# Attention heads on two halves of the array rows, scores and turned scores issued in turn

**Profiler page.** How to read it: one execution, slowest core, us unless ns; L and a number is a source line. 1 busy time by engine, 2 the same in 40 slices (tenths; PEclk the granted TensorE clock), 3 DMA queues, 4 the chain that set the end, 5 groups by cost and what they waited for, 6 DMA issues and landing times. The chain is left out here.

```text
span 372.8 us, 10307 instructions
## 1 busy us (share of the span) xinstructions
PE 293.6 (79%) x3079; PEld 238.7 (64%) x3079; DVE 258.3 (69%) x816; ACT 207.5 (56%) x521; POOL 157.4 (42%) x180
## 2 busy tenths in 40 slices
PE   1265798898979989899898999884309999999990
PEld 0235688666757767666675767452208988989890
DVE  6568553577787888889988898545504766767670
ACT  0451434386776866858676665750005676767650
POOL 8459510020160273452643707183821445445452
PEclk9985766599999999999999999995557999999996
DMA  5959986345654557476573620100253334333310
GB/s 117 282 197 231 196 286 175 67 163 152 178 158 115 177 135 185 155 180 183 157 204 115 166 71 21 51 29 31 86 166 93 83 85 111 98 97 89 94 37 0
DMA packets 64887, 48.62 MB, mean 130 GB/s; under 512 B 8433, under 2 KB 60062, under 8 KB 64848
## 3 DMA queue, kind: packets, MB, share of 16 engines
q1 hardware_dynamic: 56064, 38.22, 37.7%
q0 software_dynamic: 2864, 6.50, 5.1%
q10 hardware_dynamic: 5920, 3.43, 3.5%
HBM read 27.59 MB, written 21.06 MB: 130 GB/s over the span
## 5 line engine op out<-in xcount | busy, mean ns | idle before, releaser
L909 DVE TENSOR_REDUCE neg_max<-s_bank 128x4 f32<-128x512 f32 x128 | 86.7, 685 | 18.2 <-PE s_bank L1139 17.5
L566 ACT ACTIVATE e_ring<-st_bank 128x512 f32<-128x512 f32 x128 | 75.5, 598 | 32.7 <-PE st_bank L1129 26.3
L488 POOL DMA_INDIRECT out_dram<-xn,q_stack x40 | 39.4, 985 | 53.5 <-DVE xn L1018 46.9
L1139 PE MATMUL s_bank<-k_stack,q_stack 97*128 97x128 bf16 x512 | 52.1, 228 | 6.0 <-DMA k_stack<-mask_scr 3.9
L1129 PE MATMUL st_bank<-q_stack,k_stack 100*128 100x256 bf16 x256 | 49.4, 275 | 4.8 <-DVE b1T L781 1.8
L1139 PEld LDWEIGHTS s_bank<-k_stack,q_stack 97*128 97x128 bf16 x512 | 41.0, 103 | 12.1 <-DVE neg_max L909 4.0
L1287 PE MATMUL pv_bank<-w_stage 128*128 128x128 f32 x320 | 42.8, 277 | 1.0 <-DVE w_stage L993 1.0
L1108 PE MATMUL pv_bank<-e_ring,v_blk 128*32 128x128 f32 x1024 | 41.7, 281 | 0.0
L652 ACT ACTIVATE w_rawT<-w1T 128x512 f32 x40 | 25.2, 630 | 27.2 <-issue 21.5
L1287 PEld LDWEIGHTS pv_bank<-w_stage 128*128 128x128 f32 x320 | 39.0, 192 | 1.7 <-DVE w_stage L993 1.5
L457 POOL TENSOR_TENSOR q_parts<-q_rest,q_parts 128x512 bf16<-128x512 f32 x8 | 9.3, 1158 | 68.2 <-ACT q_parts L577 68.2
(11 more groups left out here) (175 smaller groups left out, 583.7 us busy)
## 6 DMA issues: line engine op xcount, KB each, us to landing
q_stack<-q_scr SPq DMA_DIRECT2D x32, 192.0 KB
k_stack<-k_scr SPq DMA_DIRECT2D x16, 384.0 KB
q_stack<-routed SPq DMA_DIRECT2D x40, 130.0 KB, 2.1
q_scr<-q_parts SPq DMA_DIRECT2D x8, 384.0 KB, 3.6
k_scr<-k_parts SPq DMA_DIRECT2D x8, 384.0 KB, 2.3
ctx_in<-in_ctx_dram SPq DMA_DIRECT2D x8, 256.0 KB, 3.3
w_stage<-in_L_ffn_W_dram SPq DMA_DIRECT2D x8, 256.0 KB, 5.3
q_scr<-q_parts SPq DMA_DIRECT2D x8, 256.0 KB, 3.7
```

The lines of the kernel that those rows point to most:

```text
L488: pool.indirect_dma_start(out=out_rows, out_offset=bass.IndirectOffsetOnAxis(ap=tile_in[q][:, TOKEN:TOKEN + 1].bitcast(I32), axis=0), in_= ...
L566: act.activation(e_ring[:, pos % 4], st_bank[:, pos % 2], ACT.Exp).then_inc(s["exp_done"], 1)
L909: dve.tensor_reduce(neg_max[:, (pos // 4) % 2, SG * (pos % 4):SG * (pos % 4 + 1)], s_bank[:, pos % 2], AX.X, ALU.max, negate=True).then_in ...
L1139: last = pe.matmul(s_bank[:, pos % 2, j, :], q_stack[(r + 1) % 2][0:KROWS, pr, j % 2, S * b:S * (b + 1)], k_stack[(r + 1) % 2][0:KROWS, pr ...
```

**Timings so far.**

- median of three runs: 370.14 us
- the profiled execution: 374.58 us, span 372.8 us
- TensorE busy: 293.6 us (79%)
- VectorE busy: 258.3 us (69%)
- ScalarE busy: 207.5 us (56%)
- score products L1139: 512, 52.1 us, mean 228 ns
- turned products L1129: 256, 49.4 us, mean 275 ns
- maximum on VectorE L909: 128, 86.7 us, mean 685 ns
- exponential on ScalarE L566: 128, 75.5 us, mean 598 ns

**Task.**

```python
# x, ctx: (32, 128, 128) f32; 16 heads of width 8
q, k, v = split_heads(layernorm(x), Wq), split_heads(ctx, Wk), split_heads(ctx, Wv)
scores = einsum('bhqd,bhkd->bhqk', q, k) / sqrt(8)
scores = where(arange(S) >= valid_lens, -1e9, scores)
x = x + einsum('bhqk,bhkd->bhqd', softmax(scores), v) merged @ Wo.T
f = layernorm(x)                     # 4096 tokens
expert = argmax(f @ centroids.T)     # one of 8, 128 -> 512 -> 128 each
out = x + alpha * (f + relu(h @ W1[expert].T + b1) @ W2[expert].T + b2) + (1 - alpha) * f
```

**Patch.** Each of the two heads that share the array gets rows of its own, 0 to 51 and 64 to 115: 48 rows of parts, one of the mask and three of the maxima. Head h and head h + 8 are on the two halves, and nothing is padded with zeros. A turned product takes one head (52 rows, 128 columns) instead of two (100 rows, 256 columns). The scores' order of heads is rotated by two groups, so that the scores of a position lie on the other half of the rows than its turned scores, and the eight products of a position are issued in turn. The query stack is half as large; its fill and the fill of ones, the loads and the waits on them follow. The bytes loaded stay the same.

```diff
-    SROWS = 2 * HROWS
-    KROWS = SROWS + 1
+    HALF = 64
+    KROWS = HROWS + 1
...
-        q_stack = [sb(f"q_stack{i}", [P, NPAIR, 2, TOK], BF16) for i in range(2)]
+        q_stack = [sb(f"q_stack{i}", [P, NSIDE, TOK], BF16) for i in range(2)]
...
-                sp.dma_start(k_stack[r][0:SROWS, :, columns], k_scr.rearrange("(s i) c t -> (i c) s t", i=16)[:, :, columns]).then_inc(s["stack_in"], 16)
+                for stack, scr in ((q_stack, q_scr), (k_stack, k_scr)):
+                    rows = scr.rearrange("(i s d) c t -> i (d c) s t", i=2, d=DH)
+                    for i in range(2):
+                        sp.dma_start(stack[r][HALF * i:HALF * i + HROWS, :, columns], rows[i][:, :, columns]).then_inc(s["stack_in"], 16)
...
-                flat = q_stack[i][:, :, :, :].rearrange("p a b t -> p (a b t)").bitcast(F32)
-                pool.memset(flat[0:SROWS], 0.0).then_inc(s[f"stack_init{i}"], 1)
-                pool.memset(flat[SROWS:KROWS], ONE_ONE).then_inc(s[f"stack_init{i}"], 1)
-                pool.wait_ge(s[f"stack_init{i}"], 2)
+                pool.memset(q_stack[i][:, :, :].rearrange("p s t -> p (s t)").bitcast(F32), ONE_ONE).then_inc(s[f"stack_init{i}"], 1)
...
-                dve.memset(k_stack[i][SROWS:MROWS, :, :].rearrange("p s t -> p (s t)").bitcast(F32), ONE_ONE).then_inc(s["ones_init"], 1)
+                for q in (1, 3):
+                    dve.memset(k_stack[i][QUAD * q:QUAD * (q + 1), :, :].rearrange("p s t -> p (s t)").bitcast(F32), ONE_ONE).then_inc(s["ones_init"], 1)
...
+            def turned_scores(j, b, g, pos, buf):
+
+                at, head = HALF * (g // 2), SG * (g % 2) + j
+                return pe.matmul(st_bank[:, pos % 2, j, :], k_stack[buf][at:at + MROWS, head, S * b:S * (b + 1)],
+                                 q_stack[buf][at:at + MROWS, head, S * b:S * (b + 1)], start=True, stop=True)
+
+            def scores(j, b, g, pos, buf):
+                at, head = HALF * (g // 2), SG * (g % 2) + j
+                return pe.matmul(s_bank[:, pos % 2, j, :], q_stack[buf][at:at + KROWS, head, S * b:S * (b + 1)],
+                                 k_stack[buf][at:at + KROWS, head, S * b:S * (b + 1)], start=True, stop=True)
...
-                        for j in range(2):
-                            last = pe.matmul(st_bank[:, pos % 2, 2 * j:2 * j + 2, :], k_stack[r][0:MROWS, 2 * g + j, S * b:S * (b + 1)],
-                                             q_stack[r][0:MROWS, 2 * g + j, :, S * b:S * (b + 1)], start=True, stop=True)
-                        last.then_inc(s["st_done"], 1)
+                        if not sc:
+                            for j in range(SG):
+                                last = turned_scores(j, b, g, pos, r)
+                            last.then_inc(s["st_done"], 1)
...
-                        for j in range(4):
-                            pr = 2 * g + j // 2
-                            last = pe.matmul(s_bank[:, pos % 2, j, :], q_stack[(r + 1) % 2][0:KROWS, pr, j % 2, S * b:S * (b + 1)],
-                                             k_stack[(r + 1) % 2][0:KROWS, pr, S * b:S * (b + 1)], start=True, stop=True)
+                        for j in range(SG):
+                            if st:
+                                last_turned = turned_scores(j, b, g, pos, r)
+                            last = scores(j, b, (g + 2) % 4, pos, (r + 1) % 2)
+                        if st:
+                            last_turned.then_inc(s["st_done"], 1)
                         last.then_inc(s["s_done"], 1)
```

More of the change, by code:

```diff
@@ L37, in xattn_ffn_kernel @@
     SLOTS = CB * (H // SG)
-    NPAIR = H // 2
+    NSIDE = H // 2
+    HALF = 64
     NT = 6
     HROWS = NT * DH
-    SROWS = 2 * HROWS
-    KROWS = SROWS + 1
+    KROWS = HROWS + 1
     MROWS = KROWS + 3
@@ L105, in xattn_ffn_kernel @@
         k_rest = sb("k_rest", [P, TOK])
-        q_stack = [sb(f"q_stack{i}", [P, NPAIR, 2, TOK], BF16) for i in range(2)]
-        k_stack = [sb(f"k_stack{i}", [P, NPAIR, TOK], BF16) for i in range(2)]
+        q_stack = [sb(f"q_stack{i}", [P, NSIDE, TOK], BF16) for i in range(2)]
+        k_stack = [sb(f"k_stack{i}", [P, NSIDE, TOK], BF16) for i in range(2)]
         v_blk = [sb(f"v_blk{i}", [P, VSIZE + VW]) for i in range(2)]
@@ L192, in xattn_ffn_kernel @@
         empty = sb("empty", [P, PW])
-        stack_mem = q_stack[0][:, :, :, :].rearrange("p s i t -> p (s i t)").bitcast(F32)
-        tile_in = [stack_mem[:, 512 * i:512 * i + PW] for i in range(UN)]
+        stack_mem = [t[:, :, :].rearrange("p s t -> p (s t)").bitcast(F32) for t in (q_stack[0], k_stack[0])]
+        tile_in = [stack_mem[i // 4][:, 512 * (i % 4):512 * (i % 4) + PW] for i in range(UN)]
         zT = [q_rest[:, P * i:P * (i + 1)] for i in range(4)]
@@ L271, in load_stack @@
             def load_stack(c, r, half, columns):
-                q_rows = q_scr.rearrange("(s i d) c t -> i (d c) s t", i=2, d=DH)
-                for i in range(2):
-                    sp.dma_start(q_stack[r][HROWS * i:HROWS * (i + 1), :, i, columns], q_rows[i][:, :, columns]).then_inc(s["stack_in"], 16)
-                sp.dma_start(k_stack[r][0:SROWS, :, columns], k_scr.rearrange("(s i) c t -> (i c) s t", i=16)[:, :, columns]).then_inc(s["stack_in"], 16)
+                for stack, scr in ((q_stack, q_scr), (k_stack, k_scr)):
+                    rows = scr.rearrange("(i s d) c t -> i (d c) s t", i=2, d=DH)
+                    for i in range(2):
+                        sp.dma_start(stack[r][HALF * i:HALF * i + HROWS, :, columns], rows[i][:, :, columns]).then_inc(s["stack_in"], 16)
                 two = mask_scr[bass.ds(CB * c + 2 * half, 2)].rearrange("b t -> (b t)")
-                sp.dma_start(k_stack[r][SROWS:KROWS, :, columns], two.rearrange("(o p n) -> o p n", o=1, p=1).broadcast_to([1, NPAIR, 2 * S])).then_inc(s["stack_in"], 16)
+                sp.dma_start(k_stack[r][HROWS:HROWS + HALF + 1:HALF, :, columns], two.rearrange("(o p n) -> o p n", o=1, p=1).broadcast_to([2, NSIDE, 2 * S])).then_inc(s["stack_in"], 16)
             def step(t, r):
@@ L286, in step @@
                         sp.wait_ge(s["st_done"], SLOTS * (k - 2))
-                    sp.wait_ge(s["stack_in"], 128 * (k - 1) + 64)
+                    sp.wait_ge(s["stack_in"], 160 * (k - 1) + 80)
                     sp.sem_inc(s["sp_turn"])
@@ L295, in step @@
                     if not (known and k == 0):
-                        sp.wait_ge(s["stack_in"], 128 * k)
+                        sp.wait_ge(s["stack_in"], 160 * k)
                     for ready, scr, (lo, hi), parts, (first, end) in (("q_hi", q_scr, (0, 3), q_parts, (0, 1)),
@@ L312, in step @@
                     if known and k < 2:
-                        sp.wait_ge(s[f"stack_init{r}"], 2)
-                        sp.wait_ge(s["ones_init"], r + 1)
+                        sp.wait_ge(s[f"stack_init{r}"], 1)
+                        sp.wait_ge(s["ones_init"], 2 * r + 2)
                         sp.wait_ge(s["mask_written"], 16)
@@ L541, in max_out @@
                 if not (isinstance(c, int) and c == 0 and half == 0):
-                    act.wait_ge(s["m_in"], 16 * (2 * c + half))
+                    act.wait_ge(s["m_in"], 32 * (2 * c + half))
                 act.activation(mT[:, :], mT_ps, ACT.Copy).then_inc(s["mT_ready"], 1)
@@ L549, in max_rows @@
                 act.wait_ge(s["m_written"], 16 * (2 * c + half + 1))
-                act.dma_start(q_stack[buf][KROWS:MROWS, :, :, 2 * S * half:2 * S * (half + 1)].rearrange("p s i t -> p (s i) t"),
-                              m_scr.rearrange("(p h b) t -> p h (b t)", p=3, b=2)).then_inc(s["m_in"], 16)
+                for i in range(2):
+                    act.dma_start(q_stack[buf][HALF * i + KROWS:HALF * i + MROWS, :, 2 * S * half:2 * S * (half + 1)],
+                                  m_scr.rearrange("(p i h b) t -> i p h (b t)", p=3, i=2, b=2)[i]).then_inc(s["m_in"], 16)
             def step(t, r):
@@ L908, in step @@
                             dve.wait_ge(s["mp_ready"], 2 * (k - 1) + pos // 8)
-                        dve.tensor_reduce(neg_max[:, (pos // 4) % 2, SG * (pos % 4):SG * (pos % 4 + 1)], s_bank[:, pos % 2], AX.X, ALU.max,
+                        dve.tensor_reduce(neg_max[:, (pos // 4) % 2, SG * ((pos + 2) % 4):SG * ((pos + 2) % 4 + 1)], s_bank[:, pos % 2], AX.X, ALU.max,
                                           negate=True).then_inc(s["max_done"], 1)
@@ L1121, in step @@
                     if st and known and k == 2 and pos == 0:
-                        pe.wait_ge(s["ones_init"], 2)
+                        pe.wait_ge(s["ones_init"], 4)
                     if st:
                         if pos % 8 == 0:
-                            pe.wait_ge(s["m_in"], 16 * (2 * (k - 2) + pos // 8 + 1))
+                            pe.wait_ge(s["m_in"], 32 * (2 * (k - 2) + pos // 8 + 1))
                         pe.wait_ge(s["exp_done"], SLOTS * (k - 2) + pos + 1)
-                        for j in range(2):
```

(15 more changed lines are left out.)

**Outcome.** Slower: a run takes 5.4% more time than it did.

The changed kernel takes 392.37 us against 371.59 us for the kernel before (medians of 10 runs each). The ratio is 1.054, with a 95% interval from 1.048 to 1.061: slower. The clock in what follows is the granted clock of TensorE, the share of full speed that the engine was given; for an execution it is the mean over its span. Ratios and intervals compare the quicker executions of each kernel alone; the profiled execution after is one of these (387.11 us, span 385.3 us, clock 0.832) and the one before is not (374.58 us, span 372.8 us, clock 0.895), so the two spans differ by 12.5 us where the medians differ by 20.8 us.

What follows compares the result with a forecast made beforehand. It took TensorE to set the pace where the change acts, VectorE close behind (33.83 and 32.16 of 37 us). 370 us less 3 there and 2 at the start gave 365 us, 8 in 10 between 350 and 378 us.

Steps and rivals of the forecast that it cites:

- TensorE stays at full granted clock where the change acts: In the 112 shared positions: TensorE's pace was read at full granted clock, busy 33.83 of 37 us.
- The stretch that it quoted: 37 us of shared positions in the kernel before: TensorE busy 33.83 us, VectorE 32.16 us, at full granted clock.
- the products of the two halves run side by side: Shared positions: eight products in four pairs on separate row halves, a pair taking what one score product takes now.
- the added layout changes: One going in and one coming out more at almost every position: 0.2 us each time, 112 x 0.2 = 22 us.
- The products of a position and their layout changes: Per position: products fall from 0.50 to 0.25 us (28 us over 112), layout changes add 0.2 us; net 6 us saved.
- VectorE lets about half of the saving through: Shared positions: of 6 us of TensorE work saved, VectorE, nearly as busy, lets about 3 us through.
- The shorter fill at the start: Start, ahead of the first normalisation: the second constant fill (3.51 us) goes, for a gain of 2 us.
- The small operation that took 3.52 us beside the fill: VectorE at the start: the operation held 3.52 us beside the second fill would run at once.
- the forecast gain of 5 us: Whole kernel: 3 us from the shared positions and 2 us at the start, 370 to 365 us.
- The way to slower that was named: Pairs don't overlap as each product needs its own load, layout changes on top: 370 + 10 = 380 us; slower 0.20.
- The shared wait and the late signal to the exponential: Shared positions: the exponential gets its scores only at the end of the common block; no size given.

**Why the prediction was wrong.**

The main cause of the slowdown is TensorE's granted clock. The change leaves 49 and 52 of the array's 128 rows in a product, where 97 and 100 were in use before, and the clock drops to half speed in parts of attention where it did not before. In the profiled executions the shared steps went from 0.99 to 0.91 and from 162.5 to 169.5 us, and the last attention step from 1.00 to 0.52 and from 16.7 to 26.6 us.

That fewer rows are enough, without the new order, was seen in two forms that keep the old order and the old waits. The old kernel with 66 rows in its products took 393.05 us instead of 371.13, with a clock of 0.85 in the shared steps; it leaves out the mask, the maxima and most of every second head's rows, so its values differ too. The half rows with all values in place, issued one after the other, took 476.17 us, with 0.52 in these steps; here the half-row layout comes in too. Fewer rows in a product is what the two have in common; full rows in turns as in the changed kernel, with the old six products of a position, took 375.79 us, at 0.97. For the last step this is not shown: with 66 rows it ran at 1.00, and the changed kernel with 64 rows ran it at 0.50.

That the fallen clock makes the time is seen across the kernels. The time at half speed is about twice (1 - clock) times the span, as the clock is either full or half. The executions of the kernel before whose clock is on record, those with 66 rows and those with half rows one after the other, 23 in all, lie within 3 us of one line: span = 343 us + 0.40 x time at half speed, from 363.4 us at 0.93 to 490.1 us at 0.624. Added work leaves this line: with every pair issued twice the executions lie 12 to 16 us above it. The twelve of the changed kernel lie 5 to 12 us below it, so for equal time at half speed it would be the quicker kernel.

Point by point:

- The prediction took for granted that TensorE stays at full granted clock where the change acts, and so its sum has no term for the clock. This is the step that failed. The stretch that it quoted, 140 to 177 us, was at 1.00 before and at 0.96 after, and other stretches fell to 0.50. The profile has 129 us at half speed after and 78 us before; I estimate from the line 51 x 0.40 = 20 us for the difference. From the quickest and the slowest execution of the changed kernel itself, spans of 385.1 us at 0.846 and 396.8 us at 0.803, I get 0.31 instead of 0.40 and so 16 us. No run held the clock up throughout, so this stays an estimate.
- That the products of the two halves run side by side was right: the loads of a pair start at most 0.01 us apart. The Trainium skill, "TensorEngine Tiling (Array Packing)", Key Properties, says that different tiles can load weights and multiply in parallel; the trace agrees with those 0.01 us.
- The size of the added layout changes was right: 0.12 us in and 0.11 us out, where 0.2 us for both was predicted. The same section says that a change of tiling mode drains the engine; the trace agrees, with no load started in those 0.12 us. But where the weighed values follow, the way out replaces one that the kernel before had too (0.10 us), so there one change was counted too many.
- The products of a position and their layout changes, forecast at 0.25 + 0.2 us instead of the 0.50 us before, took 0.45 us. The forecast that VectorE lets about half of the saving through came to 3 us, which is 0.43 us in each of the seven shared steps. None of the changed kernel's steps in its profile stayed at full clock (0.82 to 0.97), but with its products widened to 64 rows two did. From the first turn of the normalised rows in one step to that of the next, the kernel before:

```profile
92.31:115.95 23.64, 21.58 (x281) 16.25 (x279) 18.55 (x48) 17.09 (x42) 7.32 (x9) 1.00 0.53 153
164.02:188.08 24.06, 21.71 (x286) 16.52 (x284) 21.41 (x66) 17.13 (x43) 11.33 (x14) 1.00 0.60 169
```

and the same two steps in the new order, with 64 rows:

```profile
85.43:108.42 22.99, 20.46 (x313) 13.22 (x311) 18.55 (x49) 17.02 (x41) 7.30 (x9) 1.00 0.57 156
157.81:181.60 23.79, 20.47 (x318) 13.44 (x316) 21.06 (x66) 17.32 (x42) 11.13 (x14) 1.00 0.65 171
```

They are 0.65 and 0.27 us shorter, so at full clock the forecast saving is there, and as small as forecast. Two steps of one execution are little to go by.

- The shorter fill at the start was worth 3.3 us at the first turn of the normalised rows, more than the 2 us predicted: it came at 13.09 instead of 16.42 us, and within 0.01 us of these times in every profile with the shorter and with the longer fill. The small operation that took 3.52 us beside the fill took 0.18 us. The 4.4 us by which the first turned product came earlier (64.9 instead of 69.3 us) are not all the fill's: it came at 61.9 to 67.8 us with the shorter fill and at 64.2 to 69.7 us with the longer one.
- So the forecast gain of 5 us was about right by this estimate (3.3 us and seven times 0.27 to 0.65 us make 5 to 8 us, if all of the earlier start is kept), and a loss of 16 to 20 us that it did not have covers it. Together that is an estimated loss of 8 to 15 us; the profiled spans differ by 12.5 us.
- The way to slower that was named, pairs that do not overlap and layout changes on top, did not happen. The shared wait and the late signal to the exponential, which the prediction mentioned without a price, cost 1.6% when they were put alone into the kernel before (ratio 1.016, interval 1.004 to 1.029; the medians are 375.79 and 373.8 us).

Left open is what makes the clock fall at one moment and not at another: the changed kernel with 64 rows took 372.84 us in one execution and 389.58 us in another. Open is also what side by side does to the clock: two products with 49 and 52 rows together held 0.91 in the shared steps, one after the other 0.52.

**What to carry to other kernels.**

Packing small products side by side shortened the steps here only where the granted clock held, so look at the clock of each stretch of a trial run before counting the saving. Padding that seems to waste rows can go along with a full clock that is lost without it: the zero-padded products with 97 and 100 rows held 0.99 in the shared steps, and the same products cut to 66 rows 0.85. A saving on an engine whose neighbours are almost as busy (VectorE 32.16 of 37 us here) is small even when it is real: 0.27 and 0.65 us in two steps of about 24 us. Here the loss by the clock outweighs it.

**What the runs showed that I had not expected.**

- A busy TensorE can be at half speed. In the last step of the changed kernel it was busy 25.87 of 26.3 us at 0.51. The clock fell from 1.00 while the engine worked, after a stretch with 3.73 of 4 us busy (228 to 232 us), and stayed at 0.50 through the rest of that step:

```profile
228.00:232.00 4.00, 3.73 (x65) 2.43 (x66) 3.96 (x12) 2.93 (x8) 3.57 (x5) 1.00 0.05 10
232.00:236.00 4.00, 3.39 (x48) 2.44 (x47) 3.02 (x10) 1.74 (x4) 2.42 (x3) 0.92 0.16 56
236.00:240.00 4.00, 3.86 (x33) 2.37 (x32) 1.76 (x10) 2.27 (x5) 1.53 (x2) 0.50 0.27 89
240.00:244.00 4.00, 3.86 (x39) 2.21 (x40) 1.13 (x5) 2.05 (x7) 0.00 (x0) 0.50 0.03 6
```

- The levels are two, 1.2 and 2.4 GHz: 0.50 and 1.00 in these rows, and 0.92 where a stretch holds both. The Trainium skill, "TensorE: Matmul & The Clock Gate", Part 1: The HAM clock gate, gives the same two levels, which the trace bears out with its 0.50 and 1.00.
- With fewer rows the time varied more: the kernel before spread over 367.01 to 374.02 us in its 10 runs, half rows issued one after the other over 420.27 to 491.82 us in four.
- A small VectorE operation that started beside a fill on GpSimd (5.82 to 9.33 us) took 3.52 us and ended with it; with the shorter fill, over at 4.05 us, it took 0.18 us.
